# Sum over the neighbours in split fp32r in place of the score product, with degrees, base rows and transposes moved

**Profile.** How to read it: one execution, slowest core, us unless ns; L and a number is a source line. 1 busy time by engine, 2 the same in 40 slices (tenths; PEclk the granted TensorE clock), 3 DMA queues, 4 the chain that set the end, 5 groups by cost and what they waited for, 6 DMA issues and landing times. The chain is left out here.

```text
span 406.5 us, 8049 instructions
## 1 busy us (share of the span) xinstructions
PE 393.7 (97%) x2696; PEld 356.7 (88%) x2696; DVE 335.2 (82%) x1103; ACT 283.5 (70%) x499; POOL 217.0 (53%) x200
## 2 busy tenths in 40 slices
PE   8999999999999999999999999999999999999991
PEld 7888889999898999999899998988999898999770
DVE  2477898897989889798988979897897989887884
ACT  3549575868859496785949688694868859585564
POOL 0834556565555656565565656455565555644132
PEclk9999999999999999999999999999999999999998
DMA  8832406161441616044161613317150441410004
GB/s 258 303 78 34 175 3 207 54 165 49 93 161 54 207 53 194 27 102 147 54 206 55 182 46 100 141 54 206 54 188 20 100 160 54 155 54 27 2 0 156
DMA packets 19633, 44.50 MB, mean 109 GB/s; under 512 B 4356, under 2 KB 4740, under 8 KB 19588
## 3 DMA queue, kind: packets, MB, share of 16 engines
q1 hardware_dynamic: 19016, 42.94, 32.7%
q10 hardware_dynamic: 576, 1.05, 0.7%
HBM read 35.56 MB, written 8.42 MB: 108 GB/s over the span
## 5 line engine op out<-in xcount | busy, mean ns | idle before, releaser
L276 PE MATMUL ps<-w_hi,h_lo 128*128 128x258 f32 x256 | 73.4, 287 | 0.0
L276 PE MATMUL ps<-w_lo,h_hi 128*128 128x256 f32 x256 | 72.5, 283 | 0.0
L276 PE MATMUL ps<-w_hi,h_hi 128*128 128x258 f32 x256 | 72.2, 282 | 0.0
L1024 POOL TENSOR_TENSOR q<-sq 128x512 f32<-128x512 f32 x31 | 43.1, 1389 | 40.5 <-ACT sq L532 40.5
L525 ACT ACTIVATE h<-ps,vec_cols 128x512 f32<-128x512 f32 x64 | 43.8, 684 | 14.5 <-PE ps L276 13.8
L276 PE MATMUL ps<-zt_hi,w_lo 128*128 128x512 f32 x128 | 53.3, 416 | 0.0
L1013 POOL TENSOR_TENSOR u_lo<-u,u_hi 128x512 fp32r<-128x512 f32 x28 | 36.0, 1285 | 28.6 <-ACT u_hi L539 24.9
L276 PE MATMUL ps<-zt_hi,w_hi 128*128 128x512 f32 x128 | 50.5, 394 | 0.0
L276 PE MATMUL ps<-zt_lo,w_hi 128*128 128x512 f32 x128 | 50.3, 393 | 0.0
L555 ACT ACTIVATE x<-r,nmr,rstd 128x256 f32<-128x256 f32 x64 | 33.3, 591 | 23.6 <-DVE nmr L736 23.6
L276 PEld LDWEIGHTS ps<-w_hi,h_lo 128*128 128x128 f32 x256 | 48.6, 190 | 0.0
(11 more groups left out here) (131 smaller groups left out, 1112.6 us busy)
## 6 DMA issues: line engine op xcount, KB each, us to landing
xt_in<-in_xt SPq DMA_DIRECT2D x16, 512.0 KB, 7.7
x_in<-in_x SPq DMA_DIRECT2D x16, 512.0 KB, 7.2
out_x<-y SPq DMA_DIRECT2D x15, 512.0 KB, 2.6
at_in<-in_adj_t SPq DMA_DIRECT2D x16, 256.0 KB, 5.4
a_in<-in_adj SPq DMA_DIRECT2D x16, 256.0 KB, 5.4
mask_in<-in_nodemask SPq DMA_DIRECT2D x16, 256.0 KB, 6.1
dn_rows<-dn_dram SPq DMA_DIRECT2D x16, 256.0 KB, 4.8
f<-in_w_t SPq DMA_DIRECT2D x2, 512.0 KB, 9.4
```

Source lines behind the costliest of these rows:

```text
L276: mm = nc.tensor.matmul(o if low is None or b == 0 else low, w[a], m[b], start=first and j == 0, stop=last and j == 2)
L1024: Q.tensor_tensor(q1[:, half, :], sq[:, 2 * half, :], sq[:, 2 * half + 1, :], ALU.add).then_inc(s["q1_ready"], 1)
```

**Starting point.**

| | before |
|---|---|
| time, median of 3 runs | 407.05 us (407.02 to 407.46) |
| profiled execution, its own time | 408.26 us |
| span of its profile | 406.5 us |
| TensorE matmul (PE) busy | 393.7 us, 97% |
| VectorE (DVE) busy | 335.2 us, 82% |
| ScalarE (ACT) busy | 283.5 us, 70% |
| GpSimd (POOL) busy | 217.0 us, 53% |
| granted TensorE clock, mean | 0.996 |
| from 50 to 361 us: PE busy / DVE busy | 310.52 / 271.17 of 311.00 us |
| start of the transpose of p_row in two successive groups | 177.66 and 201.33 us |
| dot products of the scores, 128x128 | 64 on VectorE, 287 ns each |
| GpSimd difference or product of 128x512 | 1.29 us |
| ScalarE cast of 128x512 / of 128x1024 | 0.62 / 1.05 us |
| the two copies to u, of which the start of hidden_stats waits, end | 188.18 us, 0.62 us for the two |

**Task.**

```python
def layer(x, adj, nodemask, Wqk, Wv, W1, b1, gamma, beta, W2, b2):   # x [64,128,256], adj [64,128,128]
    # attention block; q, k are the halves of x @ Wqk, v = x @ Wv
    agg = einsum('bij,bjd->bid', adj, k * mask[:, :, None])
    w = mask * einsum('bid,bid->bi', q, agg) / sqrt(256)
    x = layernorm(x + softmax(w, axis=1)[:, :, None] * v)
    # hypergraph block: H = (adj != 0), D and B its degrees (D weighted by adj's first row)
    h = layernorm(relu(D^-1 H B^-1 H^T (x @ W1^T) + b1)) * gamma + beta
    y = D^-1 H B^-1 H^T (h @ W2^T) + b2
    return layernorm(x + (y + x))
```

**Modification.** The program no longer loads adj as it stands and the mask as a broadcast; it takes the transposed adj, which it loads anyway, and a column form of the mask. GpSimd multiplies the two (`at_m`). TensorE sums masked neighbours of x (`agg_product`), in f32 in the first two groups and in split fp32r from the third on, for which ScalarE and GpSimd make high and low parts of `at_m` and x. The product x M has its operands exchanged, so that it comes out by rows, in the banks of v. The dot products run over 256 elements. The degrees' load that is spread over the partitions is issued ahead of the store. The base rows stand ahead of the u rows; the transpose of w stands within, and no longer before, the split product with gp; the transpose of p stands after the first v product. z is worked column block by column block, and several ScalarE steps are split or reordered. The separate last step of VectorE goes. The cut diff:

```diff
--- before.py
+++ after.py
...
@@ -69,12 +69,12 @@
         x_in = sb("x_in", [P, 2, GR, D])
         xt_in = sb("xt_in", [P, 2, DC, GN])
         at_in = sb("at_in", [P, 2, GR, N])
-        a_in = sb("a_in", [P, 2, GR, N])
-        mask_in = sb("mask_in", [P, 2, GR, N])
+        mcol = sb("mcol", [P, NG, GR])
+        at_m = sb("at_m", [P, GR, N])
+        at_hi, at_lo = sb("at_hi", [P, GR, N], F32R), sb("at_lo", [P, GR, N], F32R)
+        x_hi, x_lo = sb("x_hi", [P, GR, D], F32R), sb("x_lo", [P, GR, D], F32R)
         xt_hi, xt_lo = sb("xt_hi", [P, DC, GN], F32R), sb("xt_lo", [P, DC, GN], F32R)
-        tt = sb("tt", [P, DC, GN])
-        am = sb("am", [P, GR, N])
-        dot_junk = sb("dot_junk", [P, GR, N])
+        tt = sb("tt", [P, GR, D])
         w_col = sb("w_col", [P, GR])
         w_row = sb("w_row", [GR, N])
         w_max = sb("w_max", [GR, 1])
@@ -141,9 +141,8 @@
 
         ps = ctx.enter_context(nc.psum_tensor("ps", [P, 8, 512], F32))
         ps_flat = ps[:].rearrange("p a b -> p (a b)")
-        ps_t = ps[:, 0:2, :]
+        ps_agg = ps[:, 2:4, :].rearrange("p a (b d) -> p (a b) d", d=D)
         ps_v = ps[:, 0:2, :].rearrange("p a (b d) -> p (a b) d", d=D)
-        ps_s = ps[:, 2, :].rearrange("p (g n) -> p g n", g=GR)
         ps_w = ps[0:GR, 2, 0:N]
         ps_p = ps[:, 2, N:N + GR]
 
...
@@ -194,27 +192,21 @@
                 sp.dma_start(at_in[:, m.par], adj_t[bass.ds(m.n, 1)].rearrange("o p g n -> p (o g) n")).then_inc(
                     at_loaded[m.par], 16)
 
-            def load_am(m):
-                sp.dma_start(a_in[:, m.par], adj[bass.ds(m.n, 1)].rearrange("o p g n -> p (o g) n")).then_inc(
-                    am_loaded[m.par], 16)
-                sp.dma_start(mask_in[:, m.par], nodemask[bass.ds(m.n * GR, GR)].partition_broadcast(P)).then_inc(
-                    am_loaded[m.par], 16)
-
             def load_x(m):
                 sp.dma_start(x_in[:, m.par], xr[bass.ds(m.n, 1)].rearrange("o p g d -> p (o g) d")).then_inc(
                     x_loaded[m.par], 16)
 
             def load_xt_over(old, m):
-                sp.wait_ge(s["s_done"], old.n + 1)
+                sp.wait_ge(s["xt_lo_ready"], old.n + 1)
                 load_xt(m)
 
             def load_over(old, m):
 
                 sp.wait_ge(s["rr_ready"], old.n + 1)
                 sp.wait_ge(s["cnt_ready"], (old.n + 1) * GR)
+                sp.wait_ge(s["at_m_ready"], old.n + 1)
                 load_at(m)
-                sp.wait_ge(s["am_ready"], old.n + 1)
-                load_am(m)
+                load_xt_over(old, m)
                 sp.wait_ge(s["r1_ready"], (old.n + 1) * GR)
                 load_x(m)
 
...
@@ -239,15 +231,14 @@
             first = Group(0, 0)
             load_xt(first)
             load_at(first)
-            load_am(first)
+            sp.dma_start(mcol[:], mask_cols).then_inc(s["mcol_loaded"], 16)
+            load_x(first)
             sp.dma_start(mrow[:], mask_rows).then_inc(s["mrow_loaded"], 16)
-            load_x(first)
             sp.dma_start(vec_cols[:], vecs).then_inc(s["vec_loaded"], 16)
             sp.dma_start(w1_raw, w1_t).then_inc(s["w1_loaded"], 16)
             sp.dma_start(w2_raw, w2_t).then_inc(s["w2_loaded"], 16)
             load_xt(Group(0, 1))
             load_at(Group(0, 1))
-            load_am(Group(0, 1))
             sp.dma_start(b2_rows[:], b2.partition_broadcast(P)).then_inc(s["b2_loaded"], 16)
             load_x(Group(0, 1))
             spread_dn(first)
@@ -255,13 +246,11 @@
                 for k in range(2):
                     g, n, m = Group(it, k), Group(it, k + 1), Group(it, k + 2)
                     if m.n < NG:
-                        load_xt_over(g, m)
+                        load_over(g, m)
+                    if n.n < NG:
+                        spread_dn(n)
                     if g.n >= 2:
                         store(Group(0, g.n - 2))
-                    if n.n < NG:
-                        spread_dn(n)
-                    if m.n < NG:
-                        load_over(g, m)
             store(Group(0, NG - 2))
             store_one(Group(0, NG - 1), 2, s["y2_ready"], 1)
             store_one(Group(0, NG - 1), 3, s["y2_ready"], 2)
...
@@ -311,23 +300,29 @@
 
                 pe.wait_ge(s["xt_lo_ready"], n.n + 1)
                 wait(pe, s["r1_ready"], n.n * GR)
-                for c in range(DC):
-                    if n.n == 0:
-                        pe.wait_ge(s["m_lo_ready"], c + 1)
-                    for co in range(DC):
-                        mm = split_product(ps_t[:, co, :],
-                                           (m_hi[:, c, co * P:(co + 1) * P], m_lo[:, c, co * P:(co + 1) * P]),
-                                           (xt[0][:, c, :], xt[1][:, c, :]), c == 0, c == DC - 1)
-                mm.then_inc(s["t_done"], 1)
-
-            def s_product(n, o):
-                pe.wait_ge(s["tt_ready"], n.n + 1)
-                wait(pe, s["gp_ready"], n.n)
                 for k in range(GR):
                     for c in range(DC):
-                        mm = nc.tensor.matmul(o[:, k, :], tt[:, c, k * N:(k + 1) * N],
-                                              xt_in[:, n.par, c, k * N:(k + 1) * N], start=c == 0, stop=c == DC - 1)
-                mm.then_inc(s["s_done"], 1)
+                        if n.n == 0 and k == 0:
+                            pe.wait_ge(s["m_lo_ready"], c + 1)
+                        mm = split_product(ps_v[:, k, :], (xt[0][:, c, k * N:(k + 1) * N], xt[1][:, c, k * N:(k + 1) * N]),
+                                           (m_hi[:, c, :], m_lo[:, c, :]), c == 0, c == DC - 1)
+                mm.then_inc(s["t_done"], 1)
+
+            def agg_product(n, o):
+
+                wait(pe, s["gp_ready"], n.n)
+                if n.n < SPLIT_FROM:
+                    pe.wait_ge(s["at_m_ready"], n.n + 1)
+                    pe.wait_ge(x_loaded[n.par], 16 * (n.half + 1))
+                    for k in range(GR):
+                        mm = nc.tensor.matmul(o[:, k, :], at_m[:, k, :], x_in[:, n.par, k, :], start=True, stop=True)
+                else:
+                    pe.wait_ge(s["at_lo_ready"], n.n + 1 - SPLIT_FROM)
+                    for k in range(GR):
+                        pe.wait_ge(s["x_lo_ready"], (n.n - SPLIT_FROM) * GR + k + 1)
+                        mm = split_product(o[:, k, :], (at_hi[:, k, :], at_lo[:, k, :]),
+                                           (x_hi[:, k, :], x_lo[:, k, :]), True, True)
+                mm.then_inc(s["agg_done"], 1)
 
             def w_transpose(n):
                 pe.wait_ge(s["w_ready"], n.n + 1)
...
@@ -348,6 +343,8 @@
                 nc.tensor.transpose(ps_p, p_row[:], ident[0:GR, 0:GR]).then_inc(s["pcol_done"], 1)
 
             def v_product(n, ks=ALL, xt=xt_parts):
+                if ks[0] == 0:
+                    pe.wait_ge(s["tt_ready"], n.n + 1)
                 for k in ks:
                     for c in range(DC):
                         mm = split_product(ps_v[:, k, :], (xt[0][:, c, k * N:(k + 1) * N],
...
@@ -361,12 +358,13 @@
                 pe.wait_ge(s["gp_ready"], g.n + 1)
                 if g.n < NG - 1:
                     wait(pe, s["u0_ready"], g.n * GR)
-                for k in range(GR):
-                    pe.wait_ge(s["x1_ready"], g.n * GR + k + 1)
-                    for c in range(DC):
+                for c in range(DC):
+                    for k in range(GR):
+                        if c == 0:
+                            pe.wait_ge(s["x1_ready"], g.n * GR + k + 1)
                         mm = nc.tensor.matmul(o[:, c, k * N:(k + 1) * N], x1[:, g.par, k, c * P:(c + 1) * P],
                                               gp[:, g.par, k, :], start=True, stop=True)
-                mm.then_inc(s["z_done"], 1)
+                    mm.then_inc(s["z_done"], 1)
 
             def w1_product(g, hcs):
                 for hc in hcs:
...
@@ -429,15 +427,15 @@
                                           stop=not added or k == ks[-1])
                 mm.then_inc(s["c2_done"], len(ks))
 
-            def c2_split_product(g):
+            def c2_split_product(g, ks):
 
                 pe.wait_ge(s["gp_lo_ready"], g.n + 1)
                 pe.wait_ge(s["h_ready"], g.n * HC + HC)
-                for k in range(GR):
+                for k in ks:
                     pe.wait_ge(s["u_lo_ready"], g.n * GR + k + 1)
                     mm = split_product(ps_c2[:, k, :], (gp_hi[:, k, :], gp_lo[:, k, :]),
                                        (u_hi[:, k, :], u_lo[:, k, :]), True, True)
-                mm.then_inc(s["c2_done"], GR)
+                mm.then_inc(s["c2_done"], len(ks))
 
             def base_product(g, o):
 
...
@@ -447,37 +445,36 @@
                     nc.tensor.matmul(o[:, ks[0]:ks[-1] + 1, :], ident[:], base[:, ks[0]:ks[-1] + 1, :], start=True,
                                      stop=False)
 
-            def step(g, n, last, early=()):
+            def step(g, n, last, end=False):
```

(172 more changed lines are left out.)

**Predicted.** TensorE was taken to bound the kernel: about 0.22 us saved in each of 14 split groups, 3.1 us, less 1 us of waits, leaves 2.1 us. Forecast 405.0 us, 8 times in 10 between 402.4 and 408.3 us.

**After the run.** Slower: a run takes 6.9% more time than it did.

| | before | after |
|---|---|---|
| time, median | 407.03 us (4 runs, 407.00 to 407.46) | 435.26 us (4 runs, 435.11 to 435.81) |
| ratio | | 1.0689, 95% interval 1.0672 to 1.0705 |
| span of the profile | 406.5 us | 433.4 us |
| one step (start to start of the transpose of p_row) | 23.67 us | 25.51 us |
| TensorE waits for zt_lo, all groups | not in the list of its waits | 19.9 us |

A forecast was written before the change was run, and what follows sets the result against it.

The forecast's parts named there:

- TensorE is full: In the stretch changed, TensorE is busy 97% of the span, 23.7 us a group; only its work or waits move the end.
- The new product: On TensorE, 12 split products of 256 columns, 1.42 us, replace the 128-column f32 product of the scores, 1.71 us.
- the first product: On TensorE, it now has 24 matmuls for 12 of twice the width, some 0.07 us more a group.
- both have room: ScalarE gets about 1.7 us of casts and GpSimd about 3.9 us of differences, claimed to fit beside their other work.
- The dot products cost VectorE 0.75 us a group: Each VectorE dot product runs over 256 elements, 477 ns against 287 ns, so 0.75 us a group more.
- comes just in time: zt_lo on VectorE comes at about 192.4 to 193; 0 to 0.2 us of TensorE wait, there and at the scores' transpose.
- The other side: VectorE's chain (base, u, zt_lo, longer dots) stops TensorE 0.4 to 0.5 us a group, ending at 409.5 us; slower: chance 0.22.
- the earlier copies of u: They let the VectorE chain that leads to zt_lo start about 0.65 us sooner.
- Start and tail about even: At the kernel's ends, later first dots and a later last v product against fewer loads, about even.

**Why the prediction was wrong.**

The time forecast was 405.0 us, with a range from 402.4 to 408.3 us; it came out 435.26 us.

The main cause of the outcome, and the largest part that was taken off alone, is that GpSimd's new differences read SBUF beside VectorE, and VectorE instructions with two inputs in SBUF stand still until they end. With the differences that make the low part of x left out, the time fell from 435.26 to 422.37 us, 12.9 of the 28.2 us; with memsets in their place, which keep GpSimd at work but read nothing, it was 421.76 us. Two such differences a group, added to the kernel before with nothing else changed, cost 35.2 us (442.65 against 407.49). The rest of the 28.2 us is in part ScalarE's new order (6.8 us, see below) and in part not taken apart.

That is what the Trainium skill states in "SBUF — State Buffer", section "Who interferes with whom": a VectorE instruction with two SBUF inputs contends with a GpSimd instruction that reads SBUF, not with one that only writes; the lock is exclusive, and the order of issue decides who stands still. The traces agree on reads and writes: the variance of the hidden rows (hvar) takes 1143 ns beside the differences and 164 ns beside the memsets. The same section has tensor_scalar among the instructions that can enter a mode with two ports, which contends with GpSimd without that limit to reads; here hve (the variance with its small constant), a tensor_scalar, took 426 ns on average in the kernel with the memsets and 170 ns in the changed kernel, where it starts behind the differences.

Point by point:

- *TensorE is full, and only its work or its waits move the end.* Right for the kernel before: 310.52 of 311 us in the middle. In the changed kernel it is busy 288.57 of 311 us and a step takes 25.51 instead of 23.67 us.
- *The new product takes 1.42 us for 1.71, the first product 0.07 us more.* Right in kind: the new product takes 1.52 us from its start to the next one's (200.06 to 201.58 in the run with the low part of x made once), 0.1 us more than forecast, and the 24 matmuls of the first product stand from 199.99 to 202.84, 2.85 us for 2.76. The matmul behind the new product follows 0.23 us later instead of 0.32, so some 0.2 us a group are saved, and buried.
- *GpSimd gets 3.9 us of differences a group, ScalarE 1.7 us of casts, and both have room.* This is the step that failed. Room was read from busy shares, 53% and 70%. A busy share says nothing of what an instruction does to a neighbour. The price lay on VectorE: hvar, p_row, hmu, ve and h_lo together 51.5 us more, with nothing in their code changed. The kernel before already showed it, in the bias of the last norm, four columns that took 706 ns beside a sum of squares on GpSimd and 158 ns in the changed kernel, and in the base rows, which took 1491 ns there and 1224 ns once they stood where GpSimd is idle. Of the 51.5 us, ve and h_lo (17.8 us) met GpSimd work that was there before, at new places.
- *The dot products cost VectorE 0.75 us a group.* Right in kind and too high: 420 ns each against 287, 0.53 us a group, 8.4 us in all.
- *zt_lo, the low part that TensorE's next product needs, comes just in time, 0 to 0.2 us of wait a group.* Wrong: 1.4 us a group, 19.9 us in all. The two held instructions ahead of it, hmu and hvar, are 1.66 us longer than before, and without the differences beside them the wait was 1.3 us in all, in the one step that still made them. The forecast also set the start of zt_lo (192.29 us in the kernel before) against the moment TensorE wants it; TensorE waits for the end of its first half, at about 192.96, and started at 193.18. As the wait went away with the differences, that slip was not what cost the time.
- *The other side, named as a VectorE chain of base rows, u rows, zt_lo and dot products, ends at 409.5 us.* The place was right, the mechanism and the size were not (and 407.05 less 3.1 plus 6 is 409.9). With the base rows put back alone the time was 434.31 us, 0.95 us less.
- *ScalarE's new order was given no price, but for the earlier copies of u.* The earlier copies are there: the chain starts 0.56 us behind the start of the first product, against 1.35 us. But the order had a price. GpSimd's reciprocal root for the last norm waits until the last norm of y is read out, and the change has put half of that behind the squares. With the low parts of x and of the masked adj both made once the kernel took 421.54 us; with the norm of y in one piece besides, 414.76 us. In the changed kernel GpSimd is idle 31.4 us for it, and by the timeline ve stands beside the sum of squares that comes late by it:

```profile
L1049 POOL TENSOR_TENSOR rstd<-ve,neg_half 128x4 f32<-128x4 f32 x15 | 15.6, 1037 | 36.4 <-ACT y L579 31.4 <-DVE q L780 3.5 <-DVE ve L850 1.5
```

- *Start and tail about even.* Wrong by the traces. The fourth transpose of p_row starts at 83.15 us in the kernel before and at 88.97 in the changed one, 5.8 us later; the twelve steps from there take 23.4 us more (23.57 and 25.52 us each), and the tail is 2.3 us shorter. Part of the loss at the start is holding too: from 38.24 us two h_lo take 3.46 us, and the one w_lo takes 2.31 us for 1.22.

7.5 us over the kernel before stay when the low parts and the norm of y are taken back (414.76 against 407.26). The spans of the two profiles are 5.5 us apart: the fourth transpose of p_row is 4.9 us late, the twelve steps take 3.0 us more, the tail is 2.4 us shorter. So more of what is left arises before the fourth transpose than in the twelve steps behind it. The longer dot products, the base rows, the u_lo differences that now wait for all u rows, and the first h_lo of each step that is held by gp_lo (h_lo 899 ns against 704 on average) are left in that kernel; they weren't taken apart. How much the norm of y is worth while the low parts are made was not run either, so the parts (12.9 us, 0.8 us, which is within the noise, and 6.8 us) add up only in the order in which they were taken off.

**What to carry to other kernels.**

Before work is put on GpSimd because its busy share is low, look at which VectorE instructions will run beside it: those with two SBUF inputs, and tensor_scalar on SBUF. A small one, 0.17 us long, can cost what is left of a 1.29 us GpSimd instruction, and it does so in every round; VectorE instructions with one of their two inputs in PSUM are good company here: two zt_lo from 206.88 us, beside GpSimd's u_lo from 207.10, took 1.28 us, and none of the 32 took more than 691 ns. When an instruction with unchanged code and shape has a longer mean, compare its end with the ends on the other engine before moving anything. A short instruction with a long mean in the kernel at hand, as the 706 ns for four columns, is the sign before any change is made. TensorE's largest wait, 19.9 us, pointed to the order of work, and changing that order gave 0.95 us.

**What the runs showed of the hardware that was not expected.**

- 28 added GpSimd differences, 36 us of work at 1.29 us each, cost 35.2 us of the kernel's time with GpSimd at 53% before.
- The holding shows as busy time of the held instruction, not as idle: VectorE rose from 82% to 88% busy with the same 1103 instructions, 45.3 us, of which the longer dot products are 8.4 us.
- It goes both ways: the added differences took 1748 ns on average for 1.29 us; one that started at 186.67 us, while VectorE's base rows ran to 187.80, took 2.27 us.
- A write-only memset doesn't hold an instruction with two SBUF inputs (164 and 167 ns) and does hold a tensor_scalar on four columns (426 against 170 ns on average).
